# Four of fourteen inverse-transform groups on ScalarE and GpSimd, with a new order of the attention row and of the image turn

**Trace summary.** How to read it: one execution, slowest core, us unless ns; L and a number is a source line. 1 busy time by engine, 2 the same in 40 slices (tenths; PEclk the granted TensorE clock), 3 DMA queues, 4 the chain that set the end, 5 groups by cost and what they waited for, 6 DMA issues and landing times.

```text
span 13398.6 us, 290171 instructions
## 1 busy us (share of the span) xinstructions
PE 10752.5 (80%) x120871; PEld 9299.7 (69%) x120871; DVE 7732.4 (58%) x13708; ACT 6033.3 (45%) x7016; POOL 3730.8 (28%) x3112
## 2 busy tenths in 40 slices
PE   6888878848888888888888888877888888888886
PEld 4666668847777777777777777766777777776775
DVE  6666622245656666666566555666566666666665
ACT  4555521104444444444444444444444444444443
POOL 0000000003333333333333333333333333333332
PEclk9999988869988988988889889888899898989897
DMA  7888889941111111111111111111111111111100
GB/s 186 209 213 216 212 193 241 241 127 37 32 31 33 33 32 33 33 32 33 33 32 34 32 32 38 37 35 31 32 32 32 33 32 32 34 32 32 34 18 16
DMA packets 996827, 947.06 MB, mean 71 GB/s; under 512 B 591776, under 2 KB 936848, under 8 KB 979920
## 3 DMA queue, kind: packets, MB, share of 16 engines
q1 hardware_dynamic: 972048, 708.59, 24.5%
q0 software_dynamic: 23488, 220.21, 4.5%
HBM read 605.77 MB, written 322.96 MB: 69 GB/s over the span
## 4 chain that ended last, share of the span: by engine, by line
PE 45%; DVE 13%; issue 8%; POOL 6%; ACT 4%; DMA 2%; DVEq 0%; SPq 0%; POOLq 0%; ACTq 0%
PE c_ps L922 28%; PE c_ps L989 3%; PE c_ps L1062 3%; PE c_ps L1049 3%; POOL c_xr L1546 3%; PE c_ps L1020 2%; POOL c_xr L1550 2%; DVE c_v L1383 2%; DVE c_qt L1413 2%; DVE c_qt L1421 2%; DVE c_xr L1365 2%; PE c_ps L1002 2%; DVE c_xr L1302 1%; ACT c_qt L1182 1%; PE c_ps L1041 1%
## 5 line engine op out<-in xcount | busy, mean ns | idle before, releaser
L922 PE MATMUL c_ps<-c_xp,c_wst 128*128 128x224 f16 x45696 | 5060.2, 270 | 345.0 <-DVE c_xp L1347 345.0
L922 PEld LDWEIGHTS c_ps<-c_xp,c_wst 128*128 128x128 f16 x45696 | 4466.3, 100 | 1005.0 <-issue 692.7
L1546 POOL TENSOR_TENSOR c_xr<-c_sm,c_xr 128x448 f32<-128x448 f32 x448 | 751.4, 1677 | 3761.3 <-DVE c_xr L1365 3761.3
L1174 ACT ACTIVATE c_bs<-c_ps,c_unscale 128x448 f32<-128x448 f32 x224 | 141.7, 633 | 3127.9 <-POOL c_xr L1550 3093.6
L1571 POOL TENSOR_TENSOR c_cube<-c_sq,c_qk 128x896 f32<-128x896 f32 x448 | 925.9, 2088 | 845.7 <-ACT c_sq L1206 845.7
L1020 PE MATMUL c_ps<-c_qt,c_wproj 64*64 64x448 f32 x1792 | 370.7, 912 | 979.8 <-ACT c_qt L1182 979.8
L1140 ACT ACTIVATE c_tn<-c_xr,c_nrm 64x448 f32<-64x448 f32 (+1 forms) x960 | 1099.3, 1145 | 116.5 <-DVE c_xp L1347 101.7
L1442 DVE TENSOR_REDUCE c_s<-c_sq 128x28 f32<-128x1792 f32 x224 | 452.5, 2020 | 1141.1 <-ACT c_sq L1206 1141.1
L989 PE MATMUL c_ps<-c_wqkv,c_xn 64*128 64x192 f32 x6272 | 819.9, 377 | 173.0 <-DVE c_v L1383 165.5
L528 PE MATMUL b_ps<-b_xs,b_wt 64*64 64x64 f32 x6384 | 795.3, 299 | 172.1 <-DVE b_xj L504 162.4
L1379 DVE TENSOR_TENSOR c_qk<-c_ps,c_bqk 128x512 f32<-128x512 f32 (+1 forms) x896 | 557.8, 623 | 597.2 <-PE c_ps L989 596.8
(11 more groups left out here) (155 smaller groups left out, 18046.2 us busy)
## 6 DMA issues: line engine op xcount, KB each, us to landing
b_wt<-in_L_conv_weight SPq DMA_DIRECT2D x56, 2048.0 KB, 22.1
a_xc<-in_x SPq DMA_DIRECT2D x64, 1568.0 KB, 18.9
x<-a_x1s POOLq DMA_DIRECT2D x32, 3136.0 KB, 22.8
a_xh<-x SPq DMA_DIRECT2D x64, 1568.0 KB
c_xr<-x SPq DMA_DIRECT2D x224, 448.0 KB, 4.1
out<-c_xr SPq DMA_DIRECT2D x448, 224.0 KB, 3.1
xf<-a_freq POOLq DMA_DIRECT2D x32, 1792.0 KB, 17.6
b_xs<-xf SPq DMA_DIRECT2D x28, 2048.0 KB, 26.0
```

What stands on the lines that cost most here:

```text
L922: ins = pe.matmul(sums(c, p), wst[:, ws, pr, FIRST_TAP[p] + k].rearrange("p q o -> p (q o)"), xp[:, xs, PLANE[kind] + f, row:row + CROWS, ...
L1546: pool.tensor_tensor(here, apart(sm[:, half]).unsqueeze(1).to_broadcast([P, 2, CROWS, QW]), here, ALU.add).then_inc(s.added, 1)
```

**Old kernel.**

- median of 3 runs: 13394.39 us (13376.25 to 13402.9)
- the profiled execution's own time: 13400.7 us
- its span in the trace: 13398.6 us
- mean granted TensorE clock: 0.887 of full speed
- TensorE matmuls busy: 10752.5 us (80%)
- VectorE busy: 7732.4 us (58%)
- ScalarE busy: 6033.3 us (45%)
- GpSimd busy: 3730.8 us (28%)
- chain that ended last: TensorE 45%, VectorE 13%, issue 8%, GpSimd 6%, ScalarE 4%

**Computes.**

```python
# x: (32, 64, 112, 112) float32; gn = group norm with 32 groups
x = x + conv3x3(sign(gn(x)), round(tanh(w0))) * alpha
x = x + irfft2(per_frequency_channel_mix(rfft2(gn(x))))
x = x + conv7x7(gn(x), w2) + bias          # 64 -> 64 channels, padding 3
# 8x8 windows, 8 heads of 8 channels, linear attention with cubed, renormalised q and k
q, k, v = split(windows(gn(x)) @ Wqkv + b);  k = k + pos
q, k = (relu(t) + eps) / softplus(scale) for t in (q, k)
q, k = t**3 / |t**3| * |t| for t in (q, k)
out = (q @ (k.T @ v / 64)) / (q @ mean(k) + eps) + depthwise5x5(v)
x = x + unwindow(out @ Wproj + b)
```

**Modification.** TensorE: at the image turn the transposes and projection of the previous row stand four groups later; the first row's products begin when two chunks are ready and are reordered so that all that needs only these comes first; the last two q, k, v projections move into the first row's products. ScalarE: in a row, the eviction `conv(True)` (L1174) stands behind the turn and the squaring instead of ahead of them; at the image turn it copies groups 1, 4, 7 and 10 of the inverse transform out of PSUM, and pads only one half of the first four chunks. GpSimd adds the four copied groups to x. VectorE adds the other ten, takes statistics two groups later, pads the other half of the first four chunks, and in a row takes products 6 to 8 of the previous chunk between the q, k, v evictions instead of after them. The transfer of the last eight rows of x has a semaphore of its own. The diff without most of its context and without the names of new semaphores:

```diff
@@ -558,8 +558,12 @@
 NP = len(PRODUCTS)
+ORDER = [(p, i) for p in range(NP) for i in range(12 * PRODUCTS[p][2])]
+FIRST_ORDER = sorted(ORDER, key=lambda o: o[0] < NP - 1 and o[1] >= 3 * PRODUCTS[o[0]][2] or 2 * (o[0] == NP - 1))
 NB, NT = HALVES, NP - HALVES
 EARLY = 4
+COPIED = (1, 4, 7, 10)
+HALF_ROWS = ((slice(0, C), slice(C, P), 2), (slice(C, P), slice(0, C), 1))
 NCH = 15
@@ -732,7 +736,7 @@
-FIRST_PIECES = (0, 0, 0, 0, 0, 100, 188)
+FIRST_PIECES = (0, 40, 0, 64, 0, 150, 188)
 STAT_BANK = (4, 2)
@@ -827,6 +832,15 @@
             return places
+
+        def pad_put(k):
+            return tn[:, k % 2, PLANE["o"] + 1:SLOTS:X0_AT - PLANE["o"] - 1, :, 1:1 + QW]
+
+        def pad_get(odd):
+            return xr[:, odd].rearrange("p j (i r) -> p r j i", r=4)
+
+        def x2_copy(i):
+            return kvm[:].rearrange("p w q x -> p (w q x)")[:, N4 * (i % 2):N4 * (i % 2) + N4]
@@ -848,7 +862,7 @@
                              x1[bass.ds(n, 1)].rearrange("b hp c j w -> (b hp c) j w")[:, 8 * a:8 * a + 8]
-                             ).then_inc(x1_in[odd], 16)
+                             ).then_inc((x1_in if a < A7 - 1 else x1_end)[odd], 16)
@@ -898,15 +912,14 @@
                     c, i = divmod(at[0], CONV_MMS)
-                    p = max(q for q in range(NP) if 12 * FIRST_TAP[q] <= i)
+                    p, i = FIRST_ORDER[i] if c == 0 else ORDER[i]
                     kind, f, taps = PRODUCTS[p]
-                    i -= 12 * FIRST_TAP[p]
                     t, part = divmod(i, 3)
...
                         if p == 0:
-                            pe.wait_ge(s.lo_done, n * NCH + min(2 * c + 3, NCH))
+                            pe.wait_ge(s.lo_done, n * NCH + (2 if c == 0 else min(2 * c + 3, NCH)))
                         if p == 8:
@@ -916,12 +929,15 @@
+                    elif c == 0 and p == 0 and i == 3 * taps:
+                        pe.wait_ge(s.lo_done, n * NCH + 3)
+
                     ws, xs = ((0, 0), (0, 1), (1, 0))[part]
...
                                     xp[:, xs, PLANE[kind] + f, row:row + CROWS, col:col + QW],
-                                    start=(i == 0), stop=(i == 12 * taps - 1), skip_group_check=True)
+                                    start=(i == 0 and p % 2 == 0), stop=(i == 12 * taps - 1), skip_group_check=True)
                     if i == 12 * taps - 1:
@@ -941,9 +957,9 @@
                     if above_zero(row):
-                        if g == 4:
+                        if g == 8:
                             turn_back(row - 1)
-                        if g == 8:
+                        if g == 12:
                             give_back(row - 1)
@@ -961,7 +977,12 @@
                 for g in range(CHUNKS):
-                    pe.wait_ge(s.x2_done, n * CHUNKS + max(g - 3, 0))
+                    if g >= 4:
+                        taken = [c for c in range(g - 3) if c not in COPIED]
+                        pe.wait_ge(s.x2_done, n * (CHUNKS - len(COPIED)) + len(taken))
+                        copied = g - 3 - len(taken)
+                        if copied:
+                            pe.wait_ge(s.x2_copied, n * len(COPIED) + copied)
                     for j in range(4 * g, 4 * g + 4):
@@ -973,8 +994,7 @@
                 if above_zero(n):
-                    for g in range(1, 4):
-                        project(row, g)
+                    project(row, 1)
@@ -1034,6 +1054,11 @@
                     give_back(l - 1)
+                else:
+                    conv(pieces[1])
+                    project(l, 2)
+                    conv(pieces[3])
+                    project(l, 3)
                 conv(pieces[5])
@@ -1115,13 +1140,34 @@
                     window_rows((n - 1) * A7, 0, 1 - odd)
+                for i, c in enumerate(COPIED):
+                    act.wait_ge(s.c2_done, n * CHUNKS + (c + 1))
+                    if i >= 2:
+                        act.wait_ge(s.x2_put, n * len(COPIED) + (i - 1))
+                    elif above_zero((n - 1) * A7):
+                        act.wait_ge(s.xo_done, (n - 1) * A7)
+                    act.activation(x2_copy(i), ps[:, CONV_BANKS[c % 4], 0:N4], ACT.Copy).then_inc(s.x2_copied, 1)
+                if above_zero(n * NCH - 1):
+                    act.wait_ge(s.lo_done, n * NCH - 1)
+                zero_rows(0, HALF_ROWS)
                 deviation(2 * n)
                 act.wait_ge(s.rstd_done, 2 * n + 1)
-                for k in range(EARLY):
-                    padded_chunk(n, odd, k)
-                    if k:
-                        high_part(n, k - 1)
-                high_part(n, EARLY - 1)
+                padded_chunk(n, odd, 0)
+                padded_chunk(n, odd, 1)
+                high_part(n, 0)
+                high_part(n, 1)
+                padded_chunk(n, odd, 2)
+                padded_chunk(n, odd, 3)
+                high_part(n, 2)
+                high_part(n, 3)
+
+            def zero_rows(k, halves):
+                lo, hi = spans[k]
+                for to, of, first in halves:
+                    a, b = max(lo, first), min(hi, J + first)
+                    for row in [*range(lo, a), *range(b, hi)]:
+                        act.activation(pad_put(k)[to, :, row - lo:row - lo + 1],
+                                       ident[of, 0:W].rearrange("p (r j i) -> p r j i", r=4, j=1), ACT.Copy, scale=0.0)
@@ -1130,15 +1176,13 @@
-                O1 = PLANE["o"] + 1
-                put = tn[:, k % 2, O1:SLOTS:X0_AT - O1, :, 1:1 + QW]
-                get = xr[:, odd].rearrange("p j (i r) -> p r j i", r=4)
-                for to, of, first in ((slice(0, C), slice(C, P), 2), (slice(C, P), slice(0, C), 1)):
+                halves = HALF_ROWS[0:1] if k < EARLY else HALF_ROWS
+                if k:
+                    zero_rows(k, halves)
+                for to, of, first in halves:
                     a, b = max(lo, first), min(hi, J + first)
-                    for row in [*range(lo, a), *range(b, hi)]:
-                        act.activation(put[to, :, row - lo:row - lo + 1], get[of, :, 0:1], ACT.Copy, scale=0.0)
-                    ins = act.activation(put[to, :, a - lo:b - lo], get[of, :, a - first:b - first], ACT.Identity,
-                                         scale=nrm[of, 0, 0:1], bias=nrm[of, 0, 1:2])
+                    ins = act.activation(pad_put(k)[to, :, a - lo:b - lo], pad_get(odd)[of, :, a - first:b - first],
+                                         ACT.Identity, scale=nrm[of, 0, 0:1], bias=nrm[of, 0, 1:2])
                 ins.then_inc(s.normed, 1)
@@ -1196,7 +1240,6 @@
                 pad()
-                conv(True)
                 if a:
@@ -1204,6 +1247,7 @@
                 act.activation(sq[:], qk[:], ACT.Square).then_inc(s.u2_done, 1)
+                conv(True)
                 if a:
@@ -1295,35 +1339,59 @@
                     norm(1, 2 * n - 1, bn3)
-                dve.wait_ge(x1_in[odd], 8 * A7 * (n + (2 - odd)))
+                dve.wait_ge(x1_in[odd], 8 * (A7 - 1) * (n + (2 - odd)))
                 for c in range(CHUNKS):
-                    dve.wait_ge(s.c2_done, n * CHUNKS + (c + 1))
-                    here = xr[:, odd, ROWS * c:ROWS * c + ROWS].rearrange("p a w -> p (a w)")
-                    dve.tensor_tensor(here, ps[:, CONV_BANKS[c % 4], 0:N4], here, ALU.add).then_inc(s.x2_done, 1)
-                    if c:
-                        x2_stats(n, odd, c - 1)
-                x2_stats(n, odd, CHUNKS - 1)
+                    if c == 2 * (A7 - 1):
+                        dve.wait_ge(x1_end[odd], 8 * (n + (2 - odd)))
+                    if c not in COPIED:
+                        dve.wait_ge(s.c2_done, n * CHUNKS + (c + 1))
+                        here = xr[:, odd, ROWS * c:ROWS * c + ROWS].rearrange("p a w -> p (a w)")
+                        dve.tensor_tensor(here, ps[:, CONV_BANKS[c % 4], 0:N4], here, ALU.add).then_inc(s.x2_done, 1)
+                    if c >= 3:
+                        x2_stats(n, odd, c - 3)
+                for c in range(CHUNKS - 3, CHUNKS):
+                    x2_stats(n, odd, c)
                 dve.wait_ge(s.x2_stats, (n + 1) * CHUNKS)
...
                 row = (n - 1) * A7
+                qkv = lambda g: take_qkv(row, g) if above_zero(n) else None
+                padded_low(n, odd, 0)
+                padded_low(n, odd, 1)
+                qkv(0)
+                differ(n, 0)
+                differ(n, 1)
+                low_part(n, 0)
+                padded_low(n, odd, 2)
+                low_part(n, 1)
+                padded_low(n, odd, 3)
+                qkv(1)
+                differ(n, 2)
+                low_part(n, 2)
+                qkv(2)
+                differ(n, 3)
+                low_part(n, 3)
+                qkv(3)
                 if above_zero(n):
-                    take_qkv(row, 0)
-                    take_qkv(row, 1)
-                differ(n, 0)
-                if above_zero(n):
-                    take_qkv(row, 2)
-                low_part(n, 0)
```

(48 more changed lines are left out.)

**After the run.** The edit saved 11.0% of the run time.

The changed kernel takes 11917.41 us (median of 4 runs, 11907.83 to 11926.62) against 13385.53 us for the kernel before on the same chip: ratio 0.8902, 95% interval 0.8886 to 0.8917, 1468 us less.

The account below looks back on a forecast made before the run. The prediction took the last stage, 32 images of about 323 us each, to set the end, mostly by TensorE's order of work. From 13394 us it took 890 for the rows and 430 for the image turn: 12070 us, range 11800 to 12450.

Parts of the forecast that it names:

- 890 us said: Attention rows, TensorE's wait before the projection: about nine tenths of 979.8 us gone, 4.8 us a row, 890 us.
- 430 us said: Image turn: earlier first addition, fewer VectorE additions and earlier products save together 14 us on 31 images, 430 us.
- 6 said: Image turn, first addition: waiting only for the first six loads and an earlier output give about 6 us.
- row 0 gives 3 back: First attention row after the image turn: its later squaring returns 3 of some 9 us saved before the products.
- The way to the other side: Rows: GpSimd and ScalarE slow VectorE, the wait moves to the cube's transposes; about 13450 us; slower given 0.04.

**Why the prediction was right, and where two of its terms were off.**

**Main cause.** In each of 186 attention rows TensorE stood for about 5 us before the projection, 971 us in all that are gone in the changed kernel. The wait ran through the lists of three engines: VectorE took the last three products of the previous chunk at the end of its list, GpSimd's addition followed them, ScalarE's eviction of finished sums waited for the addition, and the copy that the projection needs, ScalarE's turn of the attention result, stood behind the eviction though it needs nothing of it. The new order of the row takes this away: with both new row orders and the old image turn the kernel took 12180.5 us against 13380.0, 1200 of the 1468 us. The rest, about 265 us, is the new image turn.

**Which part does it.** The prediction named both moves of the row together. Each cuts the chain at another link, and either alone takes the wait from 979.8 to 8.8 us. ScalarE's order alone gave 953 us (12426.9 us): GpSimd's addition was still late, and with it the third powers of q and k, the cube, which GpSimd computes right behind it, so that the cube's transposes waited 165.1 us instead of 24.1. VectorE's order alone gave 1228 us (12152.3 us): the addition is then over before the transposes, and who stands first on ScalarE no longer matters. ScalarE's move is not needed for the gain; with it the kernel took 28 us more.

**The rows were mis-sized, 890 us said, 1200 measured.** Of the wait itself the prediction was right: it put a tenth of the 979.8 us down as coming back in other waits, 890 us gained; 971 us went and 96 us came back in two waits of TensorE (58.9 and 37.1), 875 us gained. The step that failed was to put what the stop does to the matmuls behind it at nothing. In the kernel before the granted clock was 0.69 of full speed in 5 us that hold most of a stop and 0.62 in the next 5, so the matmuls there ran in part at the lower of the two levels (1.2 and 2.4 GHz); with the stop gone the whole row has 1.00. The projection's busy time fell from 370.7 to 226.4 us and that of the products from 5060.2 to 4871.7, 333 us that the forecast had left out; the 40 products right behind the projection alone went from a mean of 5.16 to 4.14 us. The Trainium skill, "TensorE: Matmul & The Clock Gate", section "What's actually happening", says that the lower clock is the default state and activity lifts it; the trace agrees, with the 0.62 right after the stop and 1.00 without one.

**The image turn was over-sized, 430 us said, about 265 measured** (ratio 0.9100 without the new turn, 0.8902 with it). From the first inverse-transform matmul to the first product it went from 64.0 to 48.1 us, 16 us for the 17 forecast. By parts, on the mean: the first addition starts 4.5 us earlier for 6 said (a figure that no row gave), the additions take 1.9 us less for 2, and from their statistics to the first product pass 9.6 us less for 9. Giving all fourteen groups back to VectorE cost 52 us of time. Starting the products on two chunks is worth 131 us, and moving the transposes later 57 us; the first addition still waits 4.4 us for the transfer of x, as before. What failed was "row 0 gives 3 back": row 0, the first attention row behind the image turn, went from 27.8 to 35.0 us, 7.2 us. Two projections moved into it behind 40 and 64 of the products, and with them the end of the attention chain: the squaring starts 15.6 us after the first product instead of 8.1, and TensorE waits 2.26 us for the scaled keys in each of 31 images. Of the 7.2 us, 3.3 are idle time of TensorE (2.3 of them before the scaled keys, 0.7 before the cube) and 3.9 busy time, from the two projections and a lower granted clock (0.87 against 0.91).

**The sum, and luck in it.** 12070 us was forecast and 11917 measured, inside the range, because a row term 310 us too small and an image-turn term 165 us too large partly cancel. That is luck: with the rows as measured and the image turn as forecast, the time would have been about 11755 us, below the range. The way to the other side, GpSimd and ScalarE slowing VectorE while the wait merely moves to the cube's transposes, shows only in small: VectorE's additions took 614 ns instead of 605; the wait was 165.1 us with ScalarE's order alone, and with both orders it did not grow (23.0 against 24.1).

**Left open.** Whether VectorE's order alone with the new turn would be faster still was not run, the two projections were not put back by themselves, and the split of the x transfer was not measured by itself.

**What to carry to other kernels.**

When a wait ends with an engine that only comes to the needed instruction late, follow that engine's list backwards: the instruction ahead of it, and what that one waited for, may lie three engines away, and cutting the chain at its far end (here VectorE's three evictions) can be worth more than reordering at the near one. Add to the price of a stop on TensorE what its matmuls lose afterwards: compare their mean time right after the stop with that of the same matmuls elsewhere. When work is moved out of a gap into the next stage, check which chain sets the end of that stage and whether the moved work begins it.

**What the runs showed of the hardware.**

The stop cost more than its idle time: 971 us of waiting brought another 333 us of busy time back with the clock, a third on top. It came back in the 48 matmuls right behind each stop: 8 of the projection, whose mean went from 912 to 576 ns, and 40 products, from 5.16 to 4.14 us together; the granted clock was 0.62 in the 5 us behind one such stop, and 1.00 over a row without one. VectorE's and ScalarE's new orders do not add up: 1228 and 953 us alone, 1200 us together.
